# Sums of squares of q and k: two channel tiles added on GpSimd before the ones-matmul of TensorE

## The diff under test

For q and for k, GpSimd adds the squares of the second channel tile onto the first, in place, and signals a new semaphore pair (`sumsq_in`). TensorE waits for that one and multiplies a single 128x256 tile with the ones, in place of two that accumulate. GpSimd's chains A and B get two more steps per piece (five in place of three), and the orders of the five streams and the list of banks are merged anew, all over the kernel. Among that, SyncE's stream begins with the two input loads of chains B and A in place of the load that chain W begins with.

```diff
@@ signals
         sq_in = both("sq_in", 2)
+        sumsq_in = both("sumsq_in", 2)
@@ TensorE, chain_a
                     dst = claim(("A", h, "sumsq", 0))
                     for q, slots in enumerate((KS, QS)):
-                        pe.wait_ge(sq_in[s].sem, sq_in[s].at(c, q + 1))
-                        for k in range(KD):
-                            mm = pe.matmul(dst[:, q * AN:(q + 1) * AN], ones[:].to_broadcast([P, P]),
-                                           kqv[:, slots.start + k, cols], start=k == 0, stop=k == KD - 1)
+                        pe.wait_ge(sumsq_in[s].sem, sumsq_in[s].at(c, q + 1))
+                        mm = pe.matmul(dst[:, q * AN:(q + 1) * AN], ones[:].to_broadcast([P, P]),
+                                       kqv[:, slots.start, cols], start=True, stop=True)
                         if q:
                             mm.then_inc(a_full[s].sem, 1)
                         yield
@@ GpSimd, chain_a
                     yield
+                    for j, slots in enumerate((KS, QS)):
+                        first = kqv[:, slots.start, cols]
+                        pool.wait_ge(sq_in[s].sem, sq_in[s].at(c, j + 1))
+                        pool.tensor_tensor(first, first, kqv[:, slots.start + 1, cols], ALU.add).then_inc(sumsq_in[s].sem, 1)
+                        yield
                     q = kqv[:, QS, cols]
@@ ORDER (PE, ACT, DVE and BANKS are new likewise)
-    "POOL": ("BAAAAHHBHBBHHHHHALHAAHHHHHHHBLBRBLHHHHRAHRHBHHBAAHLHHBHHHLHHLRAAHRHHHRHBHBHHHHLHHHHHHLTTRTLTTRHHRHHH"
-             "HHHHHHTTTTHTHHTHHHHHHHHHHHHHHT"),
-    "SP": ("WBAWWWWWWAWLBWWWRAWWBWLLLLRRRRRBALLLLLRLRRRLLRRRLLRRTT"),
+    "POOL": ("BAAABBAAAHHBAAHBBHHHHHABALHHBAHHHHHHALBABBRLHBBHHHRHARHBBHHAALHBHHHHHLHHLARABBAAHRHHHRHBHBHHHHLHHHHH"
+             "HLTTRTTLTRHRHHHHHHHHHHTTTTHHTHTHHHHHHHHHHHHHHT"),
+    "SP": ("BAWWWWWWWABWWWWWLBRWAWLLLLRRBARRRLLLLLRLRRRRLLRRLLRRTT"),
```

More of the change, by code:

```diff
@@ L141 @@
 ORDER = {
[L142 to L145, removed]
+    "PE": ("ABAAAAAAAABBBBBBBBHHAHHHHHHAAAAAAAAHHHHHBHHHHHHHHHBBBBHHHHHHHBBHBHHHBHHHHHLHLLAHHHHHHALAHAALHAHLAAAH"
+           "HHBHHBLBBRLRBBBLHBBHLHHRRHHHRLHHHLLRHHHHHHHRRRRHHHHHHHHHHAHHHHRHHLHRLLRHHHLLHLHHLLHHHBAAAAAABBAABBBB"
+           "BBLLLLRRHHHRRRHRHHHHRRHHHHLHHHHHHHLHLRHHRRRHHHHHTHHTHRHHHHHRHHHRHHLHHHHLHLHHTHLTLTLTTTRRRLTTLRLLHRHT"
+           "HHRHHHHHTLHHHHHHHRRLHHHRHHRLHHHHHHRHHHHHHRRHHHHHTHHHHTHHHHTTTTHTHHHHHTTHHHHHHHHHHHHTHHHHHHHTHHHHHHHH"
@@ L146 @@
            "HHHHHHHHHHHHHHHHHHHHHHHHHHH"),
[L147 to L157, removed]
@@ L158 @@
-    "POOL": ("BAAAAHHBHBBHHHHHALHAAHHHHHHHBLBRBLHHHHRAHRHBHHBAAHLHHBHHHLHHLRAAHRHHHRHBHBHHHHLHHHHHHLTTRTLTTRHHRHHH"
-             "HHHHHHTTTTHTHHTHHHHHHHHHHHHHHT"),
-    "SP": ("WBAWWWWWWAWLBWWWRAWWBWLLLLRRRRRBALLLLLRLRRRLLRRRLLRRTT"),
-}
[L162 to L165, removed]
+    "ACT": ("BAWWWWAWBAWWAWAAAWAWBBWWABABBAABHWAHHWHHWHBBAAHBBAAAHHWWBHHWHHWHHWABHWAAWHAWHHBAHHWLHHWWWHBBLBHLHHAH"
+            "HHBLHAHBABLBBAAHLRHBHAHLLRBLABLRLLBBBHLLAHHLLLLHHRBLLLARHHLBLLHRHBHBHRRHAARLHRRHRRHHBRHRRRLHHRHARRRH"
+            "LRHLRRHHHLLHHHRLBAAABABRAALLBLABALRALLLRLBBHRHHRHHLHHLLLHHLHHLLRBBLLHHLBLHHRRRRRRHRRHHHRRRRHHRHRRLHR"
+            "RHHHHRLRHHTHHHTLTLTLTTTTTTRLRRLTTLLLLRLLLHRHTHLLLHHLTHRLHLLHHRRRHHRLRRLHHRRRRRHHRLRRRLHHHHRRRRHHHTTH"
+            "TTTTTTTTHHHHHTTHHHHHHHTHHHHTHHHHHHHHHHHHHHHHH"),
@@ new lines @@
+    "DVE": ("AWWBWWWAWWBWWAAAAAAAAWWBWBBBABBBHWHBAWWWHAABAAHAHWWWHHBAHWAAWWLLWLHHWLWHLHWAHWWBWLBLLLLLLLLLLHBBBALH"
+            "HLBBBLRRLLRLLBRHLBAARAAALARRRLHLRLRALAHLRBLRRLLRRRLRRLLBHBBLBBBRBHLLLHRRRLLRRHLLLHLLLLLLLLARLLLLRRHR"
+            "RRHRRRRRRLLRHLHABHRRRLRLLRLHLLLRRRRLLLLLLHRRLHLLLLLRRRLLRRRRRRBRRLAARAAAAAALLLBLLRRRRRRRRRLBLLLRRRRH"
+            "BBLRLHLRHRRHLRBRBHBLHRRBLRLLLLLLHLLHLRRRRRRRRRRHRLRLHLLRLHLRLHRLRRRHRRHRRRRRRLRLLHHTTLLLLLLLLLLTLTRR"
+            "RLLTRTLRLTTLTTTRRRRRTTRRRRRRRRTTLLLLLLLLTRTTTHTLTLRRTTTHTLLRTTTTLTRHRHHLLHHRRRHLRRHRRRHHRRRRLLHLLLLL"
+            "LRHRLHHLHHLRRRRRRRHRRRHRRTTHHTTTTHHTTTHHTTTTTTHTHTTTTTTTHHHTTHHTTTTTTTTTHHHHHHHHHHHHHHHHHHTTTT"),
@@ new lines @@
+    "POOL": ("BAAABBAAAHHBAAHBBHHHHHABALHHBAHHHHHHALBABBRLHBBHHHRHARHBBHHAALHBHHHHHLHHLARABBAAHRHHHRHBHBHHHHLHHHHH"
+             "HLTTRTTLTRHRHHHHHHHHHHTTTTHHTHTHHHHHHHHHHHHHHT"),
+    "SP": ("BAWWWWWWWABWWWWWLBRWAWLLLLRRBARRRLLLLLRLRRRRLLRRLLRRTT"),
+}
+BANKS = ("2345672345672345672345672345672345672367236262623425467354673427427456324627467546732547325476326534"
+         "2765342765342765342632754735762435767243423534256347327456327456327645327453274653745374354737534742"
+         "6537246537246532465324657324657324657324657246572572345672345672563764253763742563742563742567267634"
+         "52763452763452763452763")
```

## The computation

```python
def _rms(x):
    return x * jax.lax.rsqrt(jnp.mean(x * x, axis=-1, keepdims=True) + EPS)
...
qkv = _rms(x) @ w_qkv.T
q, k, v = jnp.split(qkv, 3, axis=-1)
q = _rms(q)
k = _rms(k)
w = jnp.exp(k)
kv_cum = jnp.cumsum(w * v, axis=1)
w_cum = jnp.cumsum(w, axis=1)
y = jax.nn.sigmoid(q) * (kv_cum / (w_cum + 1e-06))
uv = y @ w_swiglu.T
u, g = jnp.split(uv, 2, axis=-1)
return x + u * jax.nn.silu(g) @ w_out.T
```

## Baseline

| | before |
|---|---|
| median of 3 runs | 383.34 us |
| the profiled execution's own time | 381.89 us |
| span of its slowest core (core 2) | 379.8 us |
| span of the fastest core | 377.5 us |
| mean granted TensorE clock, eight cores | 0.970 to 0.977 |
| TensorE matmul busy | 337.0 us (89%) |
| VectorE busy | 300.7 us (79%) |
| ScalarE busy | 277.9 us (73%) |
| GpSimd busy | 117.5 us (31%) |
| TensorE on the chain that ended last | 41% |

### One profiled run, no edit

One profiled execution on the slowest core, in us unless ns is written; L12 is line 12 of the kernel. 1 busy time (PEld: TensorE's weight loads), 2 busy tenths in 40 slices (PEclk: granted clock), 3 DMA queues, 4 the chain that ended last, 5 costly groups with the idle time before them and its releaser, 6 DMA issues.

```text
span 379.8 us, 7027 instructions; the slowest of 8 cores (377.5 to 379.8 us)
## 1 busy us (share of the span) xinstructions
PE 337.0 (89%) x2475; PEld 233.5 (61%) x2475; DVE 300.7 (79%) x802; ACT 277.9 (73%) x526; POOL 117.5 (31%) x160
## 2 busy tenths in 40 slices
PE   1986979889989999999999979967877999999894
PEld 1574868777576566556785654644746656567772
DVE  2689789896779976867799997987888978986733
ACT  4689879887778889676469667947764989865541
POOL 2003424515212454533312232212343131215223
PEclk9998999999999999999999995989999999999989
DMA  6990097400200034020052005002002010000100
GB/s 168 323 311 8 17 275 242 154 2 2 44 14 2 0 58 138 3 55 2 0 90 50 2 0 58 0 3 55 0 2 56 3 28 2 1 2 2 42 3 16
DMA packets 24427, 21.17 MB, mean 56 GB/s; under 512 B 17816, under 2 KB 22680, under 8 KB 23880
## 3 DMA queue, kind: packets, MB, share of 16 engines
q1 hardware_dynamic: 24392, 20.72, 21.0%
HBM read 15.99 MB, written 0.52 MB: 43 GB/s over the span
## 4 chain that ended last, share of the span: by engine, by line
PE 41%; ACT 21%; DVE 17%; issue 9%; DMA 6%; POOL 4%; SPq 2%; POOLq 0%; ACTq 0%; DVEq 0%
PE bank L683 12%; PE bank L685 10%; PE bank L684 10%; ACT L953 5%; DVE X L1443 4%; POOL hTl L1603 3%; DMA xa<-in_x_dram 3%; ACT hTh L1054 2%; PE bank L751 2%; PE bank L890 2%; ACT Wh L961 2%; DVE sg L1396 2%; SPq L646 2%; DMA X<-in_wpack_dram 2%; ACT sg L1045 2%
## 5 line engine op out<-in xcount | busy, mean ns | idle before, releaser
L1603 POOL TENSOR_TENSOR hTl<-sg,hTh 128x256 f16<-128x256 f32 (+5 forms) x76 | 62.2, 820 | 170.0 <-ACT hTh L1054 169.7
L953 ACT ACT_TABLE_LOAD x50 | 64.2, 1283 | 5.0 <-DVE prob L1260 1.5
L683 PE MATMUL bank<-yTh,Wh 128*128 128x256 f16 (+1 forms) x192 | 60.7, 316 | 5.1 <-POOL yTl L1594 3.6
L685 PE MATMUL bank<-yTh,Wl 128*128 128x256 f16 (+1 forms) x192 | 60.6, 316 | 0.0
L684 PE MATMUL bank<-yTl,Wh 128*128 128x256 f16 (+1 forms) x192 | 60.6, 316 | 0.0
L683 PE MATMUL bank<-Wh,hTh 128*128 128x256 f16 (+1 forms) x184 | 51.2, 278 | 5.5 <-POOL hTl L1603 4.7
L1045 ACT ACTIVATE sg<-bank 128x256 f32<-128x256 f32 (+5 forms) x76 | 32.3, 426 | 26.4 <-PE bank L685 14.9
L685 PE MATMUL bank<-Wh,hTl 128*128 128x256 f16 (+1 forms) x184 | 51.0, 277 | 0.0
L684 PE MATMUL bank<-Wl,hTh 128*128 128x256 f16 (+1 forms) x184 | 50.9, 277 | 0.0
L1396 DVE SCALAR_TENSOR_TENSOR sg<-bank,sg 128x256 f32<-128x256 f32 (+5 forms) x76 | 35.3, 472 | 15.1 <-PE bank L685 7.8
L1443 DVE SCALAR_TENSOR_TENSOR X<-pj,sm,X 128x256 f32<-128x256 f32 (+1 forms) x72 | 43.2, 613 | 2.5 <-ACT X L1113 1.5
(11 more groups left out here) (180 smaller groups left out, 821.7 us busy)
## 6 DMA issues: line engine op xcount, KB each, us to landing
xa<-in_x_dram SPq DMA_DIRECT2D x8, 256.0 KB, 6.3
drive<-in_wpack_dram SPq DMA_DIRECT2D x2, 1024.0 KB, 8.5
mine_y<-in_wpack_dram SPq DMA_DIRECT2D x1, 1024.0 KB, 10.9
pj<-in_wpack_dram SPq DMA_DIRECT2D x1, 1024.0 KB, 10.5
tok<-in_x_dram SPq DMA_DIRECT2D x4, 256.0 KB, 5.8
tok<-in_x_dram SPq DMA_DIRECT2D x2, 512.0 KB, 6.6
X<-in_wpack_dram SPq DMA_DIRECT2D x1, 1014.0 KB, 12.3
pj<-in_wpack_dram SPq DMA_DIRECT2D x1, 896.0 KB, 5.8
```

What stands on the lines that cost most here:

```text
L683: pe.matmul(dst, lhs[0], rhs[0], start=first, stop=False, skip_group_check=True)
L685: return pe.matmul(dst, lhs[1], rhs[0], start=False, stop=last, skip_group_check=True)
L953: act.preload_act_table_set(functions)
L1603: pool.tensor_tensor(hTl[0:m, n % HR, 0:cols], sg_of(which, u, i)[0][0:m], hTh[0:m, n % HR, 0:cols], ALU.subtract).then_inc(h_lo, 1)
```

## Forecast, written ahead of the run

TensorE's fixed stream was taken to bound most of the first 200 us; four to five pieces gaining 0.87 us, less 1 to 1.5 us of new waits, gave about 2.7 us off: 380.6 us, between 376.5 and 385.5 us.

## On the chip

New time over old: 1.0314, so slower.

The changed kernel takes 395.36 us in the median against 383.04 us; the ratio is 1.0314, 95% interval [1.0278, 1.0349]. It is slower by 12.3 us.

What follows compares the result with a forecast made beforehand.

Steps and rivals of the forecast that it cites:

- the sum: Over the attention pieces: four to five gain fully, less 1 to 1.5 us of new waits, about 2.7 us off.
- earlier input loads: At the kernel's start: the two input loads issued first may take a few tenths of a us off.
- what bounds the first 200 us is mostly TensorE's fixed stream: First 200 us: TensorE, busy 89% of the span, mostly sets the time; halving the tiles saves it 7.0 us of work.
- four to five pieces were to gain 0.87 us each: Attention pieces: four to five of eight gain the full 0.87 us where TensorE's feed-forward matmuls hide the GpSimd sum.
- The new waits: Attention pieces where TensorE waits for GpSimd's sums: 1 to 1.5 us in all, taken off the gain.
- The length of a sum: GpSimd's sixteen sums of a 128x256 fp32 tile: about 0.7 us each, 11 us in all.
- The strongest way to the other side: GpSimd's in-order stream: sums waiting for squares hold up hidden tiles' subtractions, half a us at each of sixteen, near 387 us.

## Looking back

### Why the prediction was wrong

**The main cause is the new order, and the sum had no term for it.** The change was costed as a local one, sums moved from TensorE to GpSimd, and the new merge of all streams was credited with no cost, only with a few tenths gained by earlier input loads. With the new order alone, and the sums where they had been, the kernel took 393.77 us against 382.81 us beside it: 11.0 us, where the whole change costs 12.3 us. With the new order and neither GpSimd's sums nor the second tiles it still took 393.35 us. The sums are the other cost, and the two overlap: in the old order the sums alone cost 8.2 us, and in the new order they add nothing that is clear of the noise. So undoing the merge alone would not have saved the change.

The delay grows between 70 and 215 us, where TensorE stood 9.9 us in the kernel with the new order alone, 13.5 us in the changed one and 4.6 us before. Part of the new order's cost has a name: ScalarE's new stream switches more often between sets of functions, with 52 table loads of 1.28 us in place of 50. That is 2.6 us of ScalarE's time; what it costs the kernel was not tested by itself. The earlier input loads did work, but only at the start: the first projection began at 13.8 us instead of 15.4 us, and by the first attention piece's y the lead was gone (32.2 against 31.9 us).

**The step "what bounds the first 200 us is mostly TensorE's fixed stream" failed.** TensorE was busy at eight or nine tenths, so its work was taken as the bound, and four to five pieces were to gain 0.87 us each. The work was sized rightly (32 of 64 instructions gone), but with only those gone, the old order kept and nothing added on GpSimd, the kernel took 384.72 us against 382.81 us, ratio 1.0043 [1.0022, 1.0063]. TensorE arrived earlier and waited longer. At 48.5 us it stood 2.6 instead of 1.7 us for a VectorE scaling, on all eight cores alike: the scaling came 4.25 us after the piece's first ones-matmul in both kernels, so the 0.87 us all became waiting. At 106 us it stood 2.0 instead of 1.1 us for a transfer, of which 0.4 us was its earlier arrival and 0.5 us a later transfer. A share of busy time near nine tenths is not a bound if the engine's next wait ends at a time that others set.

**The clock took some more, on some cores.** In that kernel the granted TensorE clock fell from 1.00 to a mean of 0.91 over 20 us on four of eight cores, twice on two of them; between 50 and 52 us core 0 had 0.50, the 1.2 GHz level in place of 2.4 GHz. A mean of 0.91 is worth 0.09 x 20 = 1.8 us of full-speed work for each such stretch. Core 0 had stood 2.6 us before the one and 2.0 us before the other. The Trainium skill, in "TensorE: Matmul & The Clock Gate", section "HAM oscillation — how this bites in real kernels", describes a matmul kernel whose waits between bursts drop TensorE to the lower clock for the start of the next burst. The trace agrees in part: no core of the kernel before fell in these two stretches, with waits of 1.7 and 1.1 us there, but of eight cores that stood 2.5 to 2.6 us at the same place only three fell. What decided between them is not shown. Nor is the link from those dips to the time of the slowest core isolated: three of the four cores without a dip had spans of 380.1 to 381.1 us, too. By the mean granted clock of all executions, 0.9726 against 0.9752 before, it is an estimated 1.0 us of full-speed work over 380 us. With the new order alone the mean clock was 0.9741, an estimated 0.4 us, so the clock does not explain the 11.0 us.

**The new waits were mis-sized.** They were put at 1 to 1.5 us in all. With the sums in GpSimd's old stream at the places where their squares were ready, and everything else in the old order, the kernel took 391.04 us, 6.3 us above the 384.72 us of the kernel with the same matmuls and no sum: 0.4 us for each of sixteen. The length of a sum was right (0.7 us estimated, 0.78 measured in the changed kernel). What was missing is that TensorE often had nothing to put in between. In that kernel, at 26.4 us, GpSimd stood until the first square was ready and began its sum at once, and TensorE stood 2.1 us for both; before the change it stood 1.0 us there, for the square alone. At another piece there was a queue as well: at 45.8 us a multiplication of y takes 1.29 us on GpSimd, both squares are ready meanwhile (at 46.2 and 46.7 us), the two sums start only at 47.1 us, and TensorE stands 1.28 us before its first ones-matmul. Some of the 6.3 us may again be clock: its mean was 0.968 there, against 0.973 in the kernel without the sums.

The strongest way to the other side, half a microsecond at each sum on an engine that works strictly in order and 387 us in the end, came near to the size of this one cost by luck. Its mechanism, hidden tiles held up behind the sums, does not show: with the sums in the old order TensorE's matmuls waited 4.8 us for hidden tiles, and 4.7 us before. The main cause it did not have at all.

**Still open** is which feature of the new merge costs the 11.0 us beside the table loads. The streams of the three compute engines with the banks, and those of GpSimd and SyncE, each cost time when they alone were new (ratios of 1.0516 and 1.0202), so no single stream is shown to be the cause. With the new order alone, TensorE's added standing time between 70 and 215 us is spread over many short waits: 2.1 us in all for hidden tiles, where it was 0.5 us, 2.3 us for ScalarE's sg, and the rest for VectorE and others in waits of 1.0 us or less.

### What to carry to other kernels

When a change also reorders a tuned set of fixed instruction streams, time the new order with the old work, and the new work in the old order: here the first gave 11.0 us, the second 8.2 us, and both together 12.3 us. Count what a new order adds by itself, such as table loads. Work taken off an engine gives time back only where its next wait ends earlier for it, so look at that wait and ask what ends it; if that does not move, the saving turns into standing time. Work handed to a lightly loaded engine is not free in a chain: its own length counts wherever the next engine has nothing else to do, and so does what stands ahead of it in that engine's order.

### What the runs showed of the hardware

With less work on TensorE its clock was lower in places: in 40 to 60 us the granted share went from 1.00 on all eight cores to 0.91 on three when 16 fp32 tiles were taken out, and to 0.91 on seven when GpSimd's sums were added as well. The same wait of 2.5 to 2.6 us stood before it on all eight cores of the first of these kernels, so that wait alone does not decide the clock.

GpSimd's sum of two 128x256 fp32 tiles took 714 ns at least and 727 ns in the median (776 in the mean) in the changed kernel. The Trainium skill, in "GPSIMD Engine Reference", section "3.1 Elementwise — side-by-side cycle accounting", has about 2.6 cycles per element at 1.2 GHz for an operation with two inputs, which is an estimate of 555 ns for 256 elements plus dispatch; the measured time is in line with that, with some 170 ns left for the rest.
